# Register walk over doubled exit tables, last choice rows read by group, and batch 1's halves moved to VectorE in a fused alignment and mixture-of-experts kernel

## The chip, the cores and the metric

One Trainium2 chip, one core. The metric is the device time of one execution in microseconds; lower is better. Times given for a kernel are medians of several runs.

## The reference

The input x has 4 batches of 512 rows with 128 features; the context has 4 batches of 77 rows. Per batch the context is aligned to the normalised x by dynamic time warping, and each context row is added to the rows of x that its stretch of the path covers. Then follows a mixture of experts with a shared expert.

```
def _align_one(small, large):
    D = _pairwise_euclidean(small, large)      # 77 x 512
    R = _dtw_cost(D)                           # r = d + min(up, left, diag)
    i_idx, j_idx, valid = _backtrack(R, ...)   # from the last cell to the first
    contrib = small[i_idx] * valid[:, None]
    return zeros.at[j_idx].add(contrib)

x = x + vmap(_align_one)(ctx, layernorm(x))
# on layernorm(x): sigmoid gate, top 2 of 8 experts, gelu, a shared expert,
# each row divided by its largest absolute value
x = x + _L0_ffn_ref(layernorm(x), ...)
```

## The kernel before

The work of the five engines is written out by hand, each in a block of its own, with semaphores between them. It has these stages.

The cost recurrence of the alignment runs on VectorE over 92 skewed steps. Its choices (goes left, goes diagonally) are shipped in four parts to a scratch in DRAM (`ship`, L578) and read back as rows (`read_rows`, L480): 26 groups of 3 context rows a batch, one group in one partition. `READ_BOUNDS` cuts the groups into 0 to 16, 16 to 24 and 24 to 26. For the second and third cut SyncE reads batches 0 and 1 and ScalarE batches 2 and 3, one DMA a batch; all count on `rows_in`.

From the rows VectorE and ScalarE make exit tables (`aim`, `leave`, `lift`, L1373 to L1390): for each column in which a path can stand below a group of three rows, the column in which it leaves them (`exits[:, 0]`, the whole table), and the columns in between (`exits[:, 1]` and `exits[:, 2]`, the part tables). An entry is a 16-bit float whose bits hold the column twice, plus a low bit that tells of a diagonal step. The tables are written at the even places of `exits`.

The walk follows one path a batch down 26 groups (`walk`, L522, and VectorE's own copy of it, L1409): batch 0 on ScalarE, 1 on GpSimd, 2 on VectorE, 3 on PE. A hop is a register load of one entry at the present column, an AND that leaves the column bits (`bits & (2 * S - 2)`), and the address of the next load. Beside the hops each engine notes, for each group, the three columns in which the path met its rows (`meet`: a copy of three elements, on PE a matmul of three columns). Meeting starts at hop `LAG` = 14, behind `part_exits_ready`; what is left then is done after the last hop. In its own walk VectorE also issues the remaining table operations, at hops 1, 6, 8 and 10. It then multiplies the meetings out (L1442, L1444) and PE makes the bounds of each row's stretch.

The context rows are added on PE, the sums normalised (VectorE `first_stats`, `rest_stats`, `spread`; ScalarE `deviation`, `normalise`), turned on PE, and split into two 16-bit halves: `turned_high` on ScalarE and `turned_low` on VectorE for the turned rows; `high_rows` on ScalarE and a subtraction for the rows that are sent on (`row_hi`, `row_lo`). `BY_DVE` = 2: GpSimd makes the low halves of batches 0 and 1, VectorE those of 2 and 3. The gate's logits (`ask_gate`, `keep_logits`) lead over `squash`, `choose` and `count_rows` to the slots (`place_rows`), batch 0 first and batches 1 to 3 together.

GpSimd scatters the rows by expert into DRAM with indirect DMAs (`scatter`, L757): eight for batch 0, with the two halves of batch 1's low rows between them (`low_rows`, L771), sixteen for batches 1 and 2, then eight for batch 3. SyncE copies the halves to `row_and_place2`, from which the second place of each row is scattered. Meanwhile PE, ScalarE and VectorE do the shared expert. When the early scatters have landed, SyncE loads the sorted rows and the 23 expert tiles run, after which the results are read by token, scaled and stored.

Of the kernel before, what the change touches and what calls it, by code (L numbers as in the profile page):

```python
# [26 lines left out]
ALU = mybir.AluOpType  # L27
# [4 lines left out]
B, S, H = 4, 512, 128  # L32
SMALL = 77
TILES = B * S // P
TPB = S // P
# [7 lines left out]
PER = 3  # L43
# [5 lines left out]
LAG = 14  # L49
# [25 lines left out]
BY_DVE = 2  # L75
# [13 lines left out]
def build(nc, x, ctx_in, gate_w, gate_b, up_w, up_b, down_w, down_b, sw_up, sb_up, sw_down, sb_down, out):  # L89
    with ExitStack() as stack:  # L90
# [271 lines left out]
        stats2_ready = sem("stats2_ready")  # L362
        var2_ready = sem("var2_ready")
        sd2_ready = sem("sd2_ready")
        rstd2_ready = sem("rstd2_ready")
# [26 lines left out]
        row_lo_by_dve = sem("row_lo_by_dve")  # L392
        second_places = sem("second_places")
# [91 lines left out]

        def read_results(engine, k):
# [34 lines left out]

        def walk(engine, b, meet):  # L522
# [23 lines left out]
        def _(sp):  # L546
# [61 lines left out]
            for b in range(B):  # L608
                if b < BY_DVE:
                    sp.wait_ge(row_lo_by_pool, 1 + HALVES * b)  # L610
                else:
                    sp.wait_ge(row_lo_by_dve, b - BY_DVE + 1)
# [37 lines left out]
        def _(pool):  # L650
# [97 lines left out]
            pool.wait_ge(whole_exits_ready, 1)  # L748
# [10 lines left out]
            def scatter(k, t0, t1, done):  # L759
                for t in range(t0, t1):  # L760
                    if k and t % TPB == 0:
                        pool.wait_ge(second_in[t // TPB], 16)
                    elif TPB <= t < BY_DVE * TPB and t % PARTS == 0:
                        pool.wait_ge(row_lo_by_pool, (t - TPB) // PARTS + 2)
# [20 lines left out]
            pool.wait_ge(row_lo_by_dve, 1)  # L785
# [3 lines left out]
            pool.wait_ge(row_lo_by_dve, 2)  # L789
# [27 lines left out]
        def _(act):  # L817
# [945 lines left out]
```

## Time and profile before

| | us |
|---|---|
| median of 3 runs | 250.7 (249.65 to 251.21) |
| the profiled execution | 250.01 |
| its span in the trace | 248.3 |
| busy: PE / VectorE / ScalarE / GpSimd | 157.6 / 179.4 / 135.7 / 96.1 |

The span reaches from the first to the last instruction of the program that the profile holds. DVE is VectorE, ACT ScalarE, POOL GpSimd, SP SyncE; a q behind the name means the engine's sequencer, which issues DMAs, loads registers and computes addresses, none of which counts as busy. arena_a to arena_g are buffers that hold different tensors at different times.

### The profile page before, as it was taken

The numbers are of one execution on the slowest core, as the hardware profiler recorded it, in microseconds if no ns is written. First come the engines' busy times: TensorE is split into PE (matmuls) and PEld (weight loads), VectorE is DVE, ScalarE is ACT, GpSimd is POOL, SyncE is SP. The second block draws the span as 40 slices with busy tenths as digits, with TensorE's granted clock in tenths as the row PEclk, the third lists the DMA queues.
The fourth block names the chain that finished last, engine by engine and source line by source line (L and its number), as shares of the span: only waits on it lengthen the run. The fifth ranks groups of instructions, "written<-read, shape, count | busy, mean of one in ns | idle before, by whom it ended". The sixth has DMA issues, their size and how long they took to land.

```text
span 248.3 us, 5294 instructions
## 1 busy us (share of the span) xinstructions
PE 157.6 (63%) x1239; PEld 104.5 (42%) x1240; DVE 179.4 (72%) x944; ACT 135.7 (55%) x335; POOL 96.1 (39%) x162
## 2 busy tenths in 40 slices
PE   1394008999600001465639869459999999999980
PEld 0241003443200000364323323149999999977630
DVE  1873599999994682578869998019889899992066
ACT  4544005998000402347999869128888978881031
POOL 8700003000000002401178787773776687676020
PEclk9999556999955555555557999959999999999998
DMA  6103779913403000000111443162423323110725
GB/s 180 55 1 102 92 111 339 333 27 57 92 1 73 28 0 0 4 3 0 44 52 55 151 152 107 54 161 57 124 86 90 93 78 77 34 35 24 242 101 168
DMA packets 34355, 21.62 MB, mean 87 GB/s; under 512 B 15055, under 2 KB 30377, under 8 KB 34325
## 3 DMA queue, kind: packets, MB, share of 16 engines
q1 hardware_dynamic: 31078, 15.71, 25.0%
q0 software_dynamic: 2272, 4.24, 5.1%
q10 hardware_dynamic: 975, 1.33, 1.5%
q8 instruction: 12, 0.20, 0.4%
q14 instruction: 18, 0.15, 0.2%
HBM read 12.10 MB, written 8.57 MB: 83 GB/s over the span
## 4 chain that ended last, share of the span: by engine, by line
PE 37%; DVE 32%; issue 7%; POOL 7%; DMA 6%; ACT 6%; SPq 2%; DVEq 1%; ACTq 0%
PE bank L1154 7%; PE bank L1155 7%; PE bank L1156 7%; POOL sorted_dram L766 7%; DVE arena_b L1367 6%; DVE arena_c L1358 5%; DVE arena_f L1362 4%; DVE arena_c L1359 4%; PE bank L1110 2%; DVE arena_f L1369 2%; PE bank L1216 2%; PE bank L1051 2%; ACT x_sb L913 2%; PE bank L1087 2%; DMA ctx_sb<-in_ctx 2%
## 5 line engine op out<-in xcount | busy, mean ns | idle before, releaser
L804 POOL DMA_INDIRECT expert_dram<-arena_d,arena_f x39 | 41.2, 1057 | 19.2 <-issue 6.4
L987 ACT ACTIVATE arena_f<-bank,up_bias 128x256 f32<-128x256 f32 (+1 forms) x92 | 33.2, 446 | 3.3 <-PE bank L1156 2.0
L1154 PE MATMUL bank<-arena_a,up_hi 128*128 128x256 f16 (+2 forms) x108 | 30.5, 289 | 3.1 <-ACT x L902 2.2
L1155 PE MATMUL bank<-arena_a,up_hi 128*128 128x256 f16 (+2 forms) x108 | 30.3, 287 | 0.0
L1156 PE MATMUL bank<-arena_a,up_lo 128*128 128x256 f16 (+2 forms) x108 | 30.3, 287 | 0.0
L1683 DVE TENSOR_TENSOR arena_g<-arena_f,arena_d 128x512 f16<-128x512 f32 (+1 forms) x46 | 28.4, 617 | 1.6
L1154 PE MATMUL bank<-down_hi,arena_d 128*128 x156 | 28.4, 220 | 0.8 <-DVE arena_g L1683 0.8
L1156 PE MATMUL bank<-down_hi,arena_g 128*128 x156 | 27.8, 219 | 0.0
L1155 PE MATMUL bank<-down_lo,arena_d 128*128 x156 | 27.8, 219 | 0.0
L745 POOL COPY met_at<-arena_b 32x3 f16 (+1 forms) x26 | 4.0, 181 | 60.2 <-DVE arena_b L1427 55.8
L1087 PE MATMUL bank<-arena_b,minus_one 128*128 (+1 forms) x26 | 3.9, 184 | 36.2 <-issue 36.2
L1681 DVE CAST arena_d<-arena_f 128x512 f16<-128x512 f32 (+1 forms) x46 | 19.2, 418 | 6.3 <-ACT arena_f L987 6.1
L1367 DVE TENSOR_TENSOR_SCAN arena_b<-arena_c,arena_a 64x33 f32<-64x33 f32 x92 | 20.2, 219 | 4.7 <-DMA arena_a<-dist_dram 4.7
L766 POOL DMA_INDIRECT sorted_dram<-row_and_place,slot x16 | 17.1, 1072 | 10.9 <-DVE slot L1558 6.7
L766 POOL DMA_INDIRECT sorted_dram<-arena_c,slot x16 | 17.4, 1085 | 4.7 <-issue 4.6
L1087 PEld LDWEIGHTS bank<-arena_b,minus_one 128*128 128x128 f16 x26 | 2.7, 104 | 38.1 <-issue 37.9
L999 ACT ACTIVATE arena_d<-bank,arena_f 128x128 f32<-128x128 f32 x39 | 12.8, 368 | 8.1 <-PE bank L1156 6.9
L1154 PEld LDWEIGHTS bank<-down_hi,arena_d 128*128 128x128 f16 x156 | 15.2, 97 | 2.0 <-issue 1.3
L1359 DVE TENSOR_TENSOR arena_c<-arena_b 64x32 f32<-64x32 f32 x92 | 16.0, 174 | 0.0
L1362 DVE TENSOR_TENSOR arena_f<-arena_b,arena_c 64x32 f16<-64x32 f32 x91 | 16.0, 176 | 0.0
L1156 PEld LDWEIGHTS bank<-down_hi,arena_g 128*128 128x128 f16 x156 | 15.2, 98 | 0.0
L1155 PEld LDWEIGHTS bank<-down_lo,arena_d 128*128 128x128 f16 x156 | 15.2, 97 | 0.0
(297 smaller groups left out, 434.2 us busy)
## 6 DMA issues: line engine op xcount, KB each, us to landing
arena_f<-sorted_dram SPq DMA_DIRECT2D x16, 130.0 KB, 2.4
arena_d<-in_L_ffn_up_w SPq DMA_DIRECT2D x6, 256.0 KB, 5.7
arena_d<-in_L_ffn_down_w SPq DMA_DIRECT2D x5, 256.0 KB, 5.7
sorted_dram<-padding SPq DMA_DIRECT2D x9, 130.0 KB, 2.6
x_sb<-in_x SPq DMA_DIRECT2D x4, 256.0 KB, 4.8
arena_c<-row_and_place SPq DMA_DIRECT2D x4, 256.0 KB, 2.8
arena_b<-expert_dram SPq DMA_DIRECT2D x4, 256.0 KB, 4.5
arena_c<-expert_dram ACTq DMA_DIRECT2D x4, 256.0 KB, 6.3
```

The source lines that it names most:

```text
L766: pool.indirect_dma_start(out=sorted_dram.ap(), in_=src[:, t, :], in_offset=None, out_offset=bass.IndirectOffsetOnAxis(ap=slot[:, k, t:t + ...
L804: pool.indirect_dma_start(out=expert_dram.ap(), in_=y_row[:, j % Y_SLOTS, n, :], in_offset=None, out_offset=bass.IndirectOffsetOnAxis(ap=p ...
L987: last = act.activation(hid[:, k, m, cols], banks[UP_BANK + HALVES * k + m][:, cols], ACT.Gelu, bias=bias, scale=1.0 / WSCALE)
L999: last = act.activation(y_row[:, j % Y_SLOTS, n], results_of(j, n), ACT.Copy, scale=x_row[:, j % ROW_HOMES, n, H + 1:H + 2])
L1154: pe.matmul(o, a_hi, b_hi, start=start, stop=False)
L1155: pe.matmul(o, a_hi, b_lo, start=False, stop=False)
L1156: return pe.matmul(o, a_lo, b_hi, start=False, stop=stop)
L1359: dve.tensor_tensor(best[:, s, 1:W + 1], cost[:, s, 0:W], cost[:, s, 1:W + 1], ALU.min).then_inc(inputs_ready, 1)
L1362: dve.tensor_tensor(goes_left[:, s - 1], cost[:, s, 0:W], best[:, s - 1, 1:W + 1], ALU.is_lt).then_inc(compared, 1)
L1367: dve.tensor_tensor_scan(cost[:, s + 1, :], best[:, s, :], dsk[:, s, :], BIG, ALU.min, ALU.add).then_inc(cost_ready, 1)
L1681: dve.tensor_copy(hid_hi[:, k, m, cols], hid[:, k, m, cols]).then_inc(hid_hi_ready, 1)
L1683: dve.tensor_tensor(hid_lo[:, k, m, cols], hid[:, k, m, cols], hid_hi[:, k, m, cols], ALU.subtract).then_inc(hid_ready, 1)
```

## The change

The exit tables become doubled: VectorE copies every even place of a table to the odd place beside it (`both`), so that the bits of an entry, less those of the smallest entry (`FIRST_BITS`), are a valid place without the AND. The part tables' copies come at hops 8 and 16 of VectorE's walk, its other table operations at hops 1, 9, 11 and 13, and meeting starts at hop 18. The last two groups are read by one DMA a queue: SyncE reads the next to last group of all four batches, ScalarE the last. Batch 1's high and low halves are made by VectorE between its operations for the gate; ScalarE's `high_rows(1)` and GpSimd's `low_rows` go. Some semaphores are merged.

```diff
-LAG = 14
+LAG = 18
+FIRST_BITS = 0xE400
-BY_DVE = 2
+BY_DVE = 1
+        def read_group(engine, q):
+            engine.dma_start(row_plane[q::GROUP, :].rearrange("b (t c) -> b t c", t=PER),
+                             bass.AP(tensor=choice_dram,
+                                     offset=(PAD + PER * q - ABOVE) * CHOICE_PITCH + (B - 1) * 2 * S,
+                                     ap=[[BLOCKS * CHOICE_PITCH - 2 * S, B], [CHOICE_PITCH, PER], [1, 2 * S]])
+                             ).then_inc(rows_in, 16)
+        def next_word(engine, b, q, word):
+            bits = engine.alloc_register(f"exit{q}")
+            engine.reg_load(bits, exits[b * GROUP + q:b * GROUP + q + 1, 0, word].bitcast(mybir.dt.uint16))
+            return bass.ds(engine.snap(bits, min_val=FIRST_BITS, max_val=FIRST_BITS + 2 * S - 1) - FIRST_BITS, 1)
         def walk(engine, b, meet):
...
-                bits = engine.value_load(exits[b * GROUP + q:b * GROUP + q + 1, 0, word].bitcast(mybir.dt.uint16))
-                column = bits & (2 * S - 2)
-                word = bass.ds(column, 1)
-                at.append(bass.ds(column, 1))
+                word = next_word(engine, b, q, word)
+                at.append(word)
...
-            for k in (2, 3):
-                sp.wait_ge(choice_out[k], 16)
-                read_rows(sp, k, range(B // 2))
+            sp.wait_ge(choice_out[2], 16)
+            read_rows(sp, 2, range(B // 2))
+            sp.wait_ge(choice_out[3], 16)
+            read_group(sp, QS - 2)
...
-            def low_rows(t0):
-                t = slice(t0, t0 + PARTS)
-                pool.wait_ge(row_hi_ready, t0 // TPB + 1)
-                pool.tensor_tensor(row_lo[:, t], y2[:, t, :], row_hi[:, t], ALU.subtract).then_inc(row_lo_by_pool, 1)
...
-            scatter(1, 0, PARTS, early_scattered)
-            low_rows(TPB)
-            scatter(1, PARTS, TPB, early_scattered)
-            low_rows(TPB + PARTS)
+            scatter(1, 0, TPB, early_scattered)
             pool.wait_ge(slots_ready, TOP + 1)
+            pool.wait_ge(row_lo_by_dve, 1)
             scatter(0, TPB, 2 * TPB, early_scattered)
...
-            for k in (2, 3):
-                act.wait_ge(choice_out[k], 16)
-                read_rows(act, k, range(B // 2, B))
+            act.wait_ge(choice_out[2], 16)
+            read_rows(act, 2, range(B // 2, B))
+            act.wait_ge(choice_out[3], 16)
+            read_group(act, QS - 1)
...
-            act.wait_ge(whole_exits_ready, 1)
+            act.wait_ge(whole_exits_ready, 2)
...
-            high_rows(1)
             squash(1)
...
+            def both(k):
+                return dve.tensor_copy(exits[:, k, 1::2], exits[:, k, 0::2])
...
             lift(2, reach[1], exit_of[0], 5).then_inc(whole_exits_ready, 1)
+            dve.wait_ge(whole_exits_ready, 1)
+            both(0).then_inc(whole_exits_ready, 1)
...
+                if n == 8:
+                    dve.wait_ge(table_step, 10)
+                    both(2).then_inc(part_exits_ready, 1)
...
+                if n == LAG - 2:
+                    dve.wait_ge(table_step, 13)
+                    both(1).then_inc(part_exits_ready, 1)
...
-            for g in range(1, B):
-                turned_low(g)
-                ins = keep_logits(g)
-            ins.then_inc(logits_ready, 1)
+            turned_low(1)
+            dve.wait_ge(y2_ready, 2 * TPB)
+            dve.tensor_copy(row_hi[:, batch_tiles(1)], y2[:, batch_tiles(1), :]).then_inc(high_by_dve, 1)
+            keep_logits(1)
+            dve.wait_ge(high_by_dve, 1)
+            low_rows(1)
+            turned_low(2)
+            turned_low(3)
+            keep_logits(2)
+            keep_logits(3).then_inc(logits_ready, 1)
```

PE, one hop with its meeting, in the middle of the walk (TENSOR_LOAD is the register load, REGISTER_ALU the AND, ISA an address step), of before:

```order
L528 TENSOR_LOAD arena_b
L1087 ISA
L1087 MATMUL bank<-arena_b,minus_one 128x3
L528 REGISTER_ALU
L528 ISA
```

And of the changed kernel:

```order
L531 TENSOR_LOAD arena_b
L532 ISA
L1089 MATMUL bank<-arena_b,minus_one 128x3
L531 ISA
L531 TENSOR_LOAD arena_b
```

The AND is gone from every hop; the load, one address step for the next load and one for the meeting stay.

VectorE, from batch 0's slots to the choice of batches 1 to 3 (L1488 is `turned_low`, L1514 `keep_logits`, L1522 the first operation of `choose`), of before:

```order
L1558 TENSOR_REDUCE slot<-part 128x4 x2
L1481 RECIPROCAL rstd<-sd 128x4
L1483 SCALAR_TENSOR_TENSOR shift<-mv,rstd 128x4
L1488 TENSOR_TENSOR arena_a<-bank,arena_a 128x512
L1514 SCALAR_TENSOR_TENSOR logits<-bank,gate_b_sb 128x32
L1488 TENSOR_TENSOR arena_a<-bank,arena_a 128x512
L1514 SCALAR_TENSOR_TENSOR logits<-bank,gate_b_sb 128x32
L1488 TENSOR_TENSOR arena_a<-bank,arena_a 128x512
L1514 SCALAR_TENSOR_TENSOR logits<-bank,gate_b_sb 128x32
L1522 TENSOR_REDUCE top<-score 128x12
```

And of the changed kernel (L1499 is `turned_low`, L1601 the cast to batch 1's high half, L1574 `low_rows`, L1525 `keep_logits`):

```order
L1569 TENSOR_REDUCE slot<-part 128x4 x2
L1492 RECIPROCAL rstd<-sd 128x4
L1494 SCALAR_TENSOR_TENSOR shift<-mv,rstd 128x4
L1499 TENSOR_TENSOR arena_a<-bank,arena_a 128x512
L1601 CAST row_and_place<-x_sb 128x4x128
L1525 SCALAR_TENSOR_TENSOR logits<-bank,gate_b_sb 128x32
L1574 TENSOR_TENSOR row_and_place<-x_sb,row_and_place 128x4x128
L1499 TENSOR_TENSOR arena_a<-bank,arena_a 128x512 x2
L1525 SCALAR_TENSOR_TENSOR logits<-bank,gate_b_sb 128x32 x2
L1533 TENSOR_REDUCE top<-score 128x12
```

Two operations for batch 1 come in, and the subtractions of batches 2 and 3 now stand together ahead of both their logits.

GpSimd, the scatters (L766 the indirect DMAs, L774 `low_rows`), of before:

```order
L755 TENSOR_TENSOR row_and_place<-x_sb,row_and_place 128x4x128
L766 DMA sorted_dram<-row_and_place,slot 18688x130 x4
L766 DMA sorted_dram<-arena_c,slot 18688x130 x2
L774 TENSOR_TENSOR row_and_place<-x_sb,row_and_place 128x2x128
L766 DMA sorted_dram<-arena_c,slot 18688x130 x2
L774 TENSOR_TENSOR row_and_place<-x_sb,row_and_place 128x2x128
L766 DMA sorted_dram<-row_and_place,slot 18688x130 x8
```

And of the changed kernel (L775 the indirect DMAs):

```order
L766 TENSOR_TENSOR row_and_place<-x_sb,row_and_place 128x4x128
L775 DMA sorted_dram<-row_and_place,slot 18688x130 x4
L775 DMA sorted_dram<-arena_c,slot 18688x130 x4
L775 DMA sorted_dram<-row_and_place,slot 18688x130 x8
L775 DMA sorted_dram<-arena_c,slot 18688x130 x8
```

The two subtractions between and behind the first eight scatters are gone.

## Rows read from the trace of the kernel before

**Rows 1.** Windows: stretch, length, busy (count) PE, PEld, DVE, ACT, POOL, clock, DMA.
```profile
95.44:106.16 10.72, 3.93 (x26) 2.71 (x26) 3.59 (x27) 4.04 (x26) 3.98 (x26) 0.50 0.01 2
...
114.00:136.00 22.00, 13.39 (x88) 6.77 (x87) 17.51 (x75) 20.19 (x39) 11.26 (x12) 0.55 0.12 37
136.00:162.00 26.00, 18.20 (x81) 7.10 (x79) 17.59 (x56) 17.07 (x29) 20.51 (x19) 0.98 0.36 116
```

**Rows 2.** Chain that ended last, at the last choice rows: start us, us, what.
```profile
79.17 0.61 SPq L483
...
79.84 2.76 DMA arena_f<-choice_dram
```

**Rows 3.** Line L528, the walk: duration ns min/median/max, first and last start us.
```profile
L528 PEldq TENSOR_LOAD <-arena_b x25: 283/290/479, 89.1 to 103.8; - x25
...
L528 PEldq ALU_OP  x24: 32/32/42, 89.6 to 103.6; - x24
...
L528 PEldq FUSED_REGOPS  x24: 46/46/51, 89.7 to 103.6; - x24
```

**Rows 4.** Chain that ended last, behind one of VectorE's register loads.
```profile
90.64 0.03 issue
90.68 0.04 DVEq L1411
```

**Rows 5.** Timeline of the walk's end: start us, us, engine, line, operation, [idle before].
```profile
96.82 0.17 PE L1087 MATMUL bank<-arena_b,minus_one 128*128 128x3 f16 x1 [30.80 <-issue]
...
101.87 3.39 DVE L1432 COPY met_at<-arena_b 32x3 f16<-32x3 f16 x26 [6.44 <-issue]
...
104.19 1.93 PE L1087 MATMUL bank<-arena_b,minus_one 128*128 x15 [0.47 <-issue]
...
106.16 0.24 DVE L1444 TENSOR_TENSOR met_own<-bank,own_q 32x78 f32<-32x78 f32 x1 [0.63 <-PE bank L1087]
```

**Rows 6.** Timeline from batch 1's logits to the sigmoid of batches 1 to 3.
```profile
123.85 0.19 DVE L1514 SCALAR_TENSOR_TENSOR logits<-bank,gate_b_sb 128x32 f32<-128x32 f32 x1 [0.58 <-PE bank L1127]
...
124.77 0.69 DVE L1488 TENSOR_TENSOR arena_a<-bank,arena_a 128x512 f16<-128x512 f32 x1 [0.72 <-ACT arena_a L918]
...
125.31 0.62 ACT L923 ACTIVATE row_and_place<-x_sb 128x512 f16<-128x512 f32 x1
...
127.40 0.19 DVE L1514 SCALAR_TENSOR_TENSOR logits<-bank,gate_b_sb 128x32 f32<-128x32 f32 x1 [0.58 <-PE bank L1127]
...
127.63 0.28 ACT L928 ACTIVATE score<-logits 128x96 f32<-128x96 f32 x1 [0.40 <-DVE logits L1514]
```

**Rows 7.** Timeline of the first scatter and of the slots of batches 1 to 3.
```profile
123.29 1.22 POOL L766 DMA_INDIRECT sorted_dram<-row_and_place,slot  x1 [6.09 <-DVE slot L1558]
...
129.21 0.26 DVE L1529 SCALAR_TENSOR_TENSOR score<-pick,score 128x96 f32<-128x96 f32 x1
...
133.71 0.54 DVE L1551 TENSOR_TENSOR part<-pick,place 128x96 f32<-128x96 f32 x1
134.06 0.71 POOL L774 TENSOR_TENSOR row_and_place<-x_sb,row_and_place 128x256 f16<-128x256 f32 x1
134.16 0.73 DVE L1552 TENSOR_TENSOR part<-pick,place 128x96 f32<-128x96 f32 x1
...
135.33 1.47 POOL L766 DMA_INDIRECT sorted_dram<-row_and_place,slot  x1 [0.56 <-DVE slot L1558]
```

**Rows 8.** The last early scatter, PE's first expert rows (timeline), and a window behind them.
```profile
157.71 0.96 POOL L766 DMA_INDIRECT sorted_dram<-arena_c,slot  x1 [0.30 <-issue]
...
163.23 0.58 PE L1216 MATMUL bank<-ident,arena_f 128*128 128x128 f16 x4 [5.50 <-DMA arena_f<-sorted_dram]
...
164.60:168.00 3.40, 3.40 (x21) 2.67 (x22) 0.43 (x1) 1.55 (x4) 2.48 (x4) 0.50 0.59 164
```

**Rows 9.** Timeline: a scatter of the second block and VectorE's cast beside it.
```profile
137.10 1.47 POOL L766 DMA_INDIRECT sorted_dram<-row_and_place,slot  x1 [0.30 <-issue]
...
137.93 0.42 DVE L1594 CAST arena_b<-arena_c 128x512 f16<-128x512 f32 x1
```

More of the change, by code:

```diff
@@ L392, in build @@
         row_lo_by_dve = sem("row_lo_by_dve")
+        high_by_dve = sem("high_by_dve")
         second_places = sem("second_places")
@@ L609, in _ @@
                 if b < BY_DVE:
-                    sp.wait_ge(row_lo_by_pool, 1 + HALVES * b)
+                    sp.wait_ge(row_lo_by_pool, 1)
                 else:
@@ L1407, in _ @@
             at, word = [slice(0, 1)], slice(0, 1)
-            dve.wait_ge(whole_exits_ready, 1)
+            dve.wait_ge(whole_exits_ready, 2)
             for n in range(1, QS):
                 q = QS - n
-                bits = dve.value_load(exits[2 * GROUP + q:2 * GROUP + q + 1, 0, word].bitcast(mybir.dt.uint16))
-                column = bits & (2 * S - 2)
-                word = bass.ds(column, 1)
-                at.append(bass.ds(column, 1))
+                word = next_word(dve, 2, q, word)
+                at.append(word)
                 if n == 1:
@@ L1417, in _ @@
                     leave(1, reach[2]).then_inc(table_step, 1)
-                    leave(2, exit_of[2]).then_inc(part_exits_ready, 1)
-                if n == 6:
-                    dve.wait_ge(table_step, 9)
-                    dve.tensor_tensor(below, reach[2], lowered[2], ALU.add).then_inc(table_step, 1)
+                    leave(2, exit_of[2]).then_inc(table_step, 1)
                 if n == 8:
                     dve.wait_ge(table_step, 10)
+                    both(2).then_inc(part_exits_ready, 1)
+                if n == 9:
+                    dve.tensor_tensor(below, reach[2], lowered[2], ALU.add).then_inc(table_step, 1)
+                if n == 11:
+                    dve.wait_ge(table_step, 11)
                     dve.tensor_tensor(below[:, 1:S], below[:, 1:S], reach[2][:, 0:S - 1], ALU.max).then_inc(table_step, 1)
-                if n == 10:
-                    dve.wait_ge(table_step, 11)
+                if n == 13:
+                    dve.wait_ge(table_step, 12)
                     dve.tensor_tensor_scan(exit_of[1], stays[2], below, 0.0, ALU.mult, ALU.min
-                                           ).then_inc(part_exits_ready, 1)
+                                           ).then_inc(table_step, 1)
+                if n == LAG - 2:
+                    dve.wait_ge(table_step, 13)
+                    both(1).then_inc(part_exits_ready, 1)
             dve.wait_ge(part_exits_ready, PER - 1)
@@ L1471, in rest_stats @@
                     ins = dve.bn_stats(stats[:, t, :], summed(t))
-                ins.then_inc(stats2_ready, 1)
-                dve.wait_ge(stats2_ready, g + 1)
+                ins.then_inc(stats_ready, 1)
+                dve.wait_ge(stats_ready, B + g + 1)
                 for t in group_list(g):
@@ L1558, in place_rows, with low_rows @@
                         dve.tensor_reduce(slot[:, k, t], part[:, k, t], AX_X, ALU.add).then_inc(slots_ready, 1)
+            def low_rows(b):
+                if b > BY_DVE:
+                    dve.wait_ge(row_hi_ready, b)
+                dve.tensor_tensor(row_lo[:, batch_tiles(b)], y2[:, batch_tiles(b), :], row_hi[:, batch_tiles(b)],
+                                  ALU.subtract).then_inc(row_lo_by_dve, 1)
             hold(0)
@@ L1611, in _ @@
             shared_half(1)
-            low_rows(BY_DVE)
+            low_rows(BY_DVE + 1)
             shared_half(2)
@@ L1662, in _ @@
                               ).then_inc(columns_step, 1)
-            low_rows(BY_DVE + 1)
+            low_rows(BY_DVE + 2)
             shared_half(8)
```

24 lines of the change are left out of this document (8 added, 16 removed).

## The prediction

> **What bounds the kernel now.** I cut the span into stages first [rows 1]: no engine fills it, and what a change is worth is what it moves on the chain of its own stage. Between 95.44 and 106.16 us all four computing engines are busy for only 3.6 to 4.0 of 10.7 us: there the walk runs, a chain of dependent register loads that no busy column shows. Between 114 and 136 ScalarE (20.2 of 22.0 us) and VectorE (17.5) hand the work to each other. Between 136 and 162 GpSimd is the fullest (20.5 of 26.0): the scatters. Then I read the chain of waits around the last choice rows, the register operations by line, and the timeline of the other stages. The change has a piece in each of the three and one before the first; from 162 on nothing is edited.
>
> Below, instants are those of the trace of before; what an earlier step has won is carried along and added at the end.
>
> **1. The last choice rows.** SyncE issues reads at 79.17 and at 79.84, and the last lands 2.76 us after its issue, at 82.60 [rows 2]; the tables wait for it. With one read a queue the read at 79.17 is the last, so an issue of 0.67 us goes. The read that is left carries twice the rows (24 KB for 12 KB) and may land later. Bounds: 0 (the bytes of the pair set the landing) and 0.9 (the two queues also stop following each other on the same rows). I take 0.6.
>
> **2. The walk.** PE sets the end: its last meeting matmul ends at 106.12 and VectorE's product follows at 106.16, while VectorE's own copies are over at 101.87 + 3.39 = 105.26 [rows 5]. PE's first load starts at 89.1 and its first meeting at 96.82, after 14 loads: 0.55 us a hop. Of this the load is 0.290, the AND 0.032 and the fused address step 0.046 [rows 3]; the rest, 0.185, is three gaps of 0.06. So an AND and its gap cost 0.092 a hop. The address step now takes in the subtraction of the first bit pattern; that costs between nothing and another 0.032, and I take 0.01, a small share of a step that already does several operations in 0.046. Left: 0.083 by 25 hops = 2.07 us.
>
> Against that stand three costs. (a) The first doubling sits between the last table and the first load of every engine. A single-source pass over 128x512 took 0.42 us where it cast [rows 9]; with the handing-over I take 0.45. Ends: 0.2 (both sides are two bytes wide, half a cast) and 0.7 (the two-source pass of 128x512 that reads four bytes, at 124.77 [rows 6]). (b) The first meeting moves from the 14th to the 18th load. A meeting between hops costs PE 0.67 - 0.55 = 0.12 (twelve starts from 96.82 to 104.19), one in the tail (1.93 - 0.19) / 14 = 0.125 [rows 5]. Four that change places cost 0.03 at most. (c) The last doubling is in VectorE's queue at its 16th hop. VectorE's hops shorten by 0.04 + 0.03 - 0.01 = 0.06 [rows 4], to 0.44. It starts 0.5 us after the whole table, needs 7.0 for sixteen hops, 0.4 for a slow first one and the issues between, and 0.45 for the pass: 8.4. PE's 18th load is done at 0.6 + 18 x 0.47 = 9.1. So PE waits for nothing, with 0.7 us to spare; if that cover goes, each 0.1 us counts fully.
>
> PE then ends at 106.12 - 2.07 + 0.45 + 0.03 = 104.53. VectorE shares the start cost, gets 25 x 0.06 = 1.5 back and pays 0.1 for two more issues: copies over at 104.31, its first product, if as long as the second (0.24), at 104.55. The two are level: what PE might win beyond this VectorE would keep. ScalarE and GpSimd wait for the part tables as they do now and are done earlier. The stage wins 1.55 us.
>
> **3. VectorE makes batch 1's halves.** Before: logits 1 at 123.85 after an idle 0.58, subtraction 2 at 124.77 after an idle 0.72 (it waits for ScalarE), subtraction 3 only behind logits 2, logits 3 at 127.40, and ScalarE waits 0.40 us for it [rows 6]. After: the cast (0.42) fits into the first of the two idle times and the low rows (0.69) into the second; both are filled almost to the brim, so up to 0.1 may stick out. Subtraction 3 follows subtraction 2 at 125.45, ends at 126.13, PE answers 0.58 later, and logits 3 stand at 126.72 instead of 127.40. ScalarE loses its 0.62 us at 125.31, and its table load, 1.28 long, ends at 126.7, just ahead. The sigmoid comes 0.68 earlier, and with it all behind it up to the slots. I take 0.65.
>
> **4. GpSimd no longer subtracts.** Two passes of 0.7 us leave its queue, and something else with them. VectorE's two-source passes of 128x96 take 0.26 us at 129.21; the two in front of the slots, beside GpSimd's subtraction at 134.06, took 0.54 and 0.73 [rows 7]. At the usual pace the slots come 0.75 earlier still, and the ninth scatter, which they release at 135.33, at 133.93. GpSimd itself is through its first eight in time: from 123.29 on, at 0.96 + 0.30 a scatter [rows 7, 8], the ninth could start at 133.7. So this step adds 0.75 to step 3; for the first scatters beside the new cast I take off 0.05. Bounds: 0 (the slow passes have another cause) and 0.95 (the ninth starts at once).
>
> **5. What follows.** The last early scatter starts at 157.71; SyncE loads the first rows behind it, and PE has by then waited 5.50 us [rows 8]. PE's shared part moves up by steps 1 to 3 (2.8 us), the rows by 3.5. PE keeps waiting, 4.8 us, so the full 3.5 us arrive. After that the kernel runs as before.
>
> Sum: 0.6 + 1.55 + 0.65 + 0.7 = 3.5 us. The profiled execution took 250.01 us (span 248.3 and 1.7 around it), so 246.5. It lies 0.7 below the median of the runs, 250.7, from which the same sum gives 247.2. I forecast 246.8, between the two. The bounds of the unknown terms (reads 0 to 0.9, address step 0 to 0.032, doubling 0.2 to 0.7, step 4 0 to 0.95) span 245.8 to 248.9 for this case.
>
> **Rivals.** *The clock holds.* After the wait of 5.50 us PE runs its first expert tiles at a granted clock of 0.50, the lower of its two levels: from 164.6 to 168.0 it is busy for all 3.40 us [rows 8]. If the wait of 4.8 us is too short for the fall, that work takes half, 1.7 us less: 245.1. For it speaks that the wait is shorter; against it, that 4.8 is not much less than 5.5.
>
> *The scatters give it back.* From the ninth scatter's start at 135.33 to the start of the sixteenth behind it at 157.71 there are 22.4 us; fifteen steps at 1.26 would be 18.9. The other 3.5 us are in single long ones, as 1.47 beside VectorE's cast of 137.93 [rows 9] and 1.47 at 135.33. Now the block starts with nearly the same VectorE work still ahead, so more of it may fall beside the scatters, and one more cast stands beside the first eight. If half as much again is lost, 1.8 us go: 248.6. The Trainium skill (SBUF — State Buffer, section SBUF: two separate sides) has VectorE in its two-port modes and GpSimd shut each other out for a whole instruction, and the long scatter beside the cast, 1.47 us, agrees with that. By that rule a cast moved from ScalarE to VectorE is not free for GpSimd even where VectorE was idle.
>
> *Odd addresses.* The AND made every load start at an even column; the doubled table lets odd columns be loaded too. No load of before does this. If a load at an odd column is in truth two (0.290 us more [rows 3]) and every hop lands on one, 25 hops lose 7.2 us against the 3.5 won: 254.0. If half of them do, 250.4. From 0.14 us a hop on, the change is slower than before. For it speaks only that it is untried; against it, that every load already picks two bytes out of a row. That the AND stays in another form is excluded by the order of the instructions, shown above.
>
> **How the numbers follow.** A measurement of this kernel tells about 1% from no change, 2.5 us: 248.2 and 253.2. The forecast 0.56; the clock holds 0.16; the scatters give it back, alone or with a dear doubling, 0.22; odd addresses 0.06. Faster: nearly all of the first two and a good third of the third, which ends a little under or over the bound, 0.80. Same: the rest of the third and a third of the fourth, 0.16. Slower: 0.04. The range goes from 244.9, just under the clock's case, to 249.0, over the scatters' case, and leaves out the odd addresses and the edges.
>
> **What would show it.** Right: on both queues one read of the last rows behind the two long ones, landed near 82; on PE load and address step alternating with about 0.47 us a hop; VectorE's product about 2.1 us earlier than 106.16; no second idle time in front of logits 3; passes of 128x96 at 0.26 before the slots; the ninth scatter about 3.5 us earlier; the late part unchanged in length. Wrong: loads of 0.4 us or more; a doubling near 0.7; engines that wait for the part tables after PE's 18th load; scatters whose mean rises; or a late part that is longer.

## The result, and the profile after

| | median us | ratio to before, 95% interval |
|---|---|---|
| first set: before / changed | 250.94 / 248.23 (245.93 to 249.22) | 0.9879 [0.9838, 0.9920] |
| second set, with the experiments: before / changed | 251.56 / 247.55 (246.24 to 248.83) | 0.9822 [0.9774, 0.9869] |

The changed kernel is 2.7 us faster in the first set and 4.0 in the second; 3.5 was forecast. The ratios leave out an execution that took over 1.5% longer than the fastest of its kernel. The first set's profiled execution took 248.13 us with a span of 246.2. I cut both spans at the same instants, each the start or end of one instruction in the trace, and did so with every later trace, because the two ends of the program, which nobody edited, differ from execution to execution by more than the terms under dispute. The stages, in us:

| | last choice write issued at | to the whole table's end | to VectorE's product behind PE's meetings | to the last sigmoid | to the ninth scatter | to the last early scatter | to the end |
|---|---|---|---|---|---|---|---|
| before | 77.01 | 11.92 | 17.23 | 21.47 | 7.70 | 22.38 | 90.57 |
| changed | 78.00 | 11.68 | 16.05 | 20.79 | 6.93 | 21.49 | 91.25 |
| changed, second trace | 78.28 | 11.74 | 16.05 | 20.79 | 6.94 | 22.39 | 90.74 |
| before, PE kept busy | 77.75 | 11.69 | 17.25 | 21.47 | 7.70 | 22.06 | 89.56 |
| before with the walk alone | 77.98 | 11.90 | 16.04 | 21.48 | 7.70 | 23.28 | 90.80 |
| before with the halves alone | 77.80 | 11.95 | 17.25 | 20.79 | 6.94 | 22.36 | 92.31 |
| changed, reads undone | 77.00 | 11.80 | 16.05 | 20.77 | 6.93 | 22.66 | 89.98 |

The three columns in the middle hold the walk, the halves and the slots, and they repeat to 0.02 us. The column before them holds the reads; there the traces with one read (11.68, 11.74) and with two (11.69 to 11.95) overlap. The first column and the last two hold nothing of the change, and but for the extra matmuls of "PE kept busy" nothing is edited there; still they vary by 1.3, 1.8 and 2.8 us among these seven.

**Reads.** The chain that ended last, of the changed kernel, at the last choice rows (start us, us, what; compare [rows 2]):

```profile
78.00 0.60 SPq L592
...
80.14 3.21 DMA arena_f<-choice_dram
```

One read stands behind the two long ones, as forecast, issued 2.14 us after the last choice write; but it lands 3.21 us later, where the last of the smaller reads took 2.76.

**Walk.** Registers of the new walk on PE (duration ns min/median/max, first and last start; compare [rows 3]):

```profile
L531 PEldq TENSOR_LOAD <-arena_b x25: 285/289/485, 90.3 to 102.6; - x25
...
L531 PEldq FUSED_REGOPS  x7: 52/52/52, 98.9 to 102.5; - x7
```

```profile
L532 PEldq FUSED_REGOPS  x24: 53/53/59, 90.9 to 102.9; - x24
...
L532 PEldq MOVE  x1: 33/33/33, 98.8 to 98.8; - x1
```

The AND is gone, loads are as long as before (median 289 for 290; behind the first none takes over 308, before 306), so odd columns show no cost, though the trace does not tell which loads stood at one, and the address step grew from 46 to 53 ns. Timeline of the same stretch, VectorE and PE (start us, us, engine, line, operation, [idle before]; compare [rows 5]):

```profile
88.45 1.23 DVE L1384 TENSOR_TENSOR_SCAN arena_b<-arena_c 128x512 f16<-128x512 f16 x1
89.71 0.45 DVE L1397 COPY arena_b<-arena_b 128x512 f16<-128x512 f16 x1
...
97.86 0.45 DVE L1397 COPY arena_b<-arena_b 128x512 f16<-128x512 f16 x1 [0.15 <-DVE arena_b L1435]
101.76 0.30 DVE L1443 COPY met_at<-arena_b 32x3 f16<-32x3 f16 x2 [3.45 <-issue]
102.38 3.06 DVE L1443 COPY met_at<-arena_b 32x3 f16 x24 [0.32 <-issue]
105.48 0.24 DVE L1453 TENSOR_TENSOR met_own<-met_at,own_q 96x78 f32<-96x78 f16 x1
105.73 0.24 DVE L1455 TENSOR_TENSOR met_own<-bank,own_q 32x78 f32<-32x78 f32 x1
```

```profile
98.90 0.17 PE L1089 MATMUL bank<-arena_b,minus_one 128*128 128x3 f16 x1 [30.77 <-DVE arena_b L1397]
99.48 0.19 PE L1089 MATMUL bank<-arena_b,minus_one 128*128 x1 [0.42 <-issue]
...
103.06 2.49 PE L1089 MATMUL bank<-arena_b,minus_one 128*128 x19 [0.43 <-issue]
```

The first row is the whole table's end, 89.68. The doubling takes 0.45. The last one is over at 98.31, before PE's first meeting at 98.90; that the profile names it for PE's idle 30.77 us only means that it was the last semaphore to come: the register rows above put PE's MOVE in front of that meeting at 98.8, so PE was at its loads until then. PE ends at 105.55 and VectorE's own copies at 105.44, level as forecast; but VectorE's first product is over at 105.72 and holds the second, 0.18 behind PE (0.04 before).

**Halves and slots.** Batch 1's halves on VectorE and the sigmoid on ScalarE (compare [rows 6]):

```profile
122.76 0.42 DVE L1601 CAST row_and_place<-x_sb 128x512 f16<-128x512 f32 x1
...
123.53 0.68 DVE L1574 TENSOR_TENSOR row_and_place<-x_sb,row_and_place 128x512 f16<-128x512 f32 x1
...
124.35 1.37 DVE L1499 TENSOR_TENSOR arena_a<-bank,arena_a 128x512 f16<-128x512 f32 x2
```

```profile
125.64 0.18 DVE L1525 SCALAR_TENSOR_TENSOR logits<-bank,gate_b_sb 128x32 f32<-128x32 f32 x1
126.29 0.19 DVE L1525 SCALAR_TENSOR_TENSOR logits<-bank,gate_b_sb 128x32 f32<-128x32 f32 x1 [0.48 <-PE bank L1129]
```

```profile
126.52 0.28 ACT L931 ACTIVATE score<-logits 128x96 f32<-128x96 f32 x1 [0.22 <-DVE logits L1525]
```

Subtractions 2 and 3 stand back to back (x2), and between them and logits 3 one wait for PE is left where there were two. The passes before the slots, and the scatter that they release (compare [rows 7]):

```profile
132.59 0.26 DVE L1562 TENSOR_TENSOR part<-pick,place 128x96 f32<-128x96 f32 x1
132.76 0.25 DVE L1563 TENSOR_TENSOR part<-pick,place 128x96 f32<-128x96 f32 x1
```

```profile
133.45 1.44 POOL L775 DMA_INDIRECT sorted_dram<-row_and_place,slot  x1 [0.34 <-DVE slot L1569]
```

They are back at 0.26 from 0.54 and 0.73. Two earlier passes of 128x96, beside GpSimd's first subtraction, are back at 0.26 as well, from 0.62 each (130.47 and 131.12 before). These two win nothing: PE's rank matmuls, which read what comes of them, stand in its queue behind six matmuls of the shared part, and VectorE now waits 0.96 us for them where it waited 0.28. Then PE's wait for the first expert rows, and a window of the work behind it (columns as in [rows 1]; compare [rows 8]):

```profile
160.31 0.38 PE L1218 MATMUL bank<-ident,arena_f 128*128 128x128 f16 x4 [4.09 <-DMA arena_f<-sorted_dram]
161.59 0.40 PE L1218 MATMUL bank<-ident,arena_f 128*128 128x128 f16 x2 [0.89 <-DMA arena_f<-sorted_dram]
```

```profile
161.59:167.49 5.90, 5.90 (x32) 4.45 (x33) 2.87 (x6) 3.12 (x7) 3.50 (x4) 0.50 0.43 123
```

PE starts its second tile 2.99 us earlier than before (161.59 for 164.58), but works 5.90 us at a granted clock of 0.50, the lower of its two levels, where it worked 3.45 before. That, and the 0.99 by which the program was late before its first edited instruction, were the two things that the first trace left to settle.

### The profile page after: what moved, and what is told of

Read it like the earlier page. It is cut to its first block, busy times and chain, and to the rows that moved or that the text cites. A ratio compares the mean times of both kernels' runs of the same rounds, so it can differ in the third digit from the quotient of the medians.

```text
span 246.2 us, 5204 instructions
## 1 busy us (share of the span) xinstructions
PE 161.0 (65%) x1239; PEld 106.2 (43%) x1240; DVE 180.5 (73%) x949; ACT 135.0 (55%) x334; POOL 93.7 (38%) x160
## 3 DMA queue, kind: packets, MB, share of 16 engines
HBM read 12.10 MB, written 8.57 MB: 84 GB/s over the span
## 4 chain that ended last, share of the span: by engine, by line
PE 37%; DVE 32%; POOL 7%; DMA 6%; ACT 6%; issue 5%; DVEq 4%; SPq 1%; ACTq 0%
PE bank L1156 8%; PE bank L1157 7%; PE bank L1158 7%; POOL sorted_dram L775 7%; DVE arena_b L1369 6%; DVE arena_c L1360 5%; DVE arena_f L1364 4%; DVE arena_c L1361 4%; DVEq L531 3%; PE bank L1112 2%; DVE arena_f L1371 2%; PE bank L1299 2%; PE bank L1053 2%; PE bank L1218 2%; PE bank L1055 2%
## 5 line engine op out<-in xcount | busy, mean ns | idle before, releaser
L1156 PE MATMUL bank<-arena_a,up_hi 128*128 128x256 f16 (+2 forms) x108 | 31.3, 296 | 3.0 <-ACT x L905 2.2
L1157 PE MATMUL bank<-arena_a,up_hi 128*128 128x256 f16 (+2 forms) x108 | 31.2, 294 | 0.0
L1158 PE MATMUL bank<-arena_a,up_lo 128*128 128x256 f16 (+2 forms) x108 | 30.9, 292 | 0.0
L775 POOL DMA_INDIRECT sorted_dram<-row_and_place,slot x16 | 16.6, 1035 | 10.7 <-DVE slot L1569 6.4
L775 POOL DMA_INDIRECT sorted_dram<-arena_c,slot x16 | 17.1, 1068 | 4.9 <-issue 4.9
```

Of the source, the lines that this page charges most:

```text
L775: pool.indirect_dma_start(out=sorted_dram.ap(), in_=src[:, t, :], in_offset=None, out_offset=bass.IndirectOffsetOnAxis(ap=slot[:, k, t:t + ...
L1156: pe.matmul(o, a_hi, b_hi, start=start, stop=False)
L1157: pe.matmul(o, a_hi, b_lo, start=False, stop=False)
L1158: return pe.matmul(o, a_lo, b_hi, start=False, stop=stop)
```

## The experiments

Each ratio is to the kernel before as it ran in the same set; its median was 251.58, 251.56 and 251.17 in the three sets.

**The same kernel again.** 

> The changed kernel itself, for a second trace beside the others. From the last early scatter's start to the end the first trace of it took 91.25 us, with 5.9 us of expert work at a granted clock of 0.50; from the ninth to that scatter 21.49 us. Theory F: where the clock falls and rises against the program, and which scatters meet a VectorE pass, differ from execution to execution and are no part of the change: this trace has another early part (last choice write issued between 76.6 and 78.1), a scatter block of 22.6 or so, and between 2.6 and 6 us of expert work at 0.50; the stages between, from the whole table to the sigmoid, agree with the first trace within 0.05 us. Rival G: the short scatter block and the long low stretch belong to the change: 21.5 and 5.9 again.

Stages in the table: the three edited ones agree to 0.01 us, the early part is later still (78.28, a little outside what was expected), the scatter block is 22.39, not 21.49, and PE is at 0.50 for 3.95 us of expert work, not 5.9. So the short block and the long stretch were that execution's. Theory F stands.

**Each piece alone.** The walk's edits on the kernel before (doubled tables, `next_word`, LAG 18, the waits for 2):

> The kernel before with the walk's edits alone: doubled tables, no AND, meetings from hop 18. From the end of the whole table to VectorE's product behind PE's last meeting: 17.23 in the kernel before, 16.05 in the changed one. Theory: the walk's edits make all of that, 16.0 to 16.1 here, and move everything behind it by 1.2 us; the ninth scatter, 29.17 behind that product before, stays at 29.1 to 29.2; ratio 0.994 to 0.996. Rival: the part tables' doublings or the shorter hops cost something later that the first trace hides: 28.9 or less or 29.5 or more from product to ninth scatter.

Ratio 0.9957 [0.9925, 0.9989]. Table to product 16.04, product to ninth scatter 29.18: the walk makes all of its stage and costs nothing behind it.

The halves' edits on the kernel before (`BY_DVE = 1`, cast and subtraction on VectorE, none on GpSimd):

> The kernel before with the move of batch 1's halves to VectorE alone. Whole table to product stays 17.2. Product to last sigmoid 20.8 (before 21.47), sigmoid to ninth scatter 6.93 (before 7.70): 1.45 us together. Theory: what follows is the same block of scatters in a new alignment, 21.5 to 23.3 long (before 22.1 to 22.4), so 0.5 to 2.1 us arrive, ratio 0.991 to 0.998. Rival: the subtraction beside the first scatters lengthens them and the block grows to over 23.5: nothing arrives.

Ratio 0.9905 [0.9870, 0.9940], 2.4 us, a little past the expected 0.991, with 20.79 and 6.94 in the two stages, 1.45 us together; the block of scatters, 22.36, is as long as before. The time moved by more than the stages; the interval's lower end (1.5 us) reaches them, and the rest is left open.

**The reads.** Two edits of the changed kernel: the padding write held back, and the old reads for the last rows.

```diff
+            sp.wait_ge(rows_in, 16 * (B * (len(READ_BOUNDS) - 2) + 2))
             pad(slice(PAD_ROW, PAD_ROW + ET))
```

> The changed kernel with SyncE's padding write (130 KB, issued right behind the last choice rows) held back until all choice rows have landed. Before, the last rows landed 5.59 us after the last choice write was issued, now 5.35: 0.24 won of the 0.6 forecast, and the read itself lands 3.21 us after its issue (before 2.76). Theory D, the padding's packets, which now follow the last read at once, share the DMA engines with it: the read lands 2.7 to 2.9 us after its issue, 4.9 to 5.0 after the last choice write, and the tables start 0.35 to 0.5 us earlier. Rival E, one read of 24 KB takes longer than two of 12 KB by itself: 3.1 to 3.3 us again, nothing won.

```diff
-            read_group(sp, QS - 2)
+            read_rows(sp, 3, range(B // 2))
...
-            read_group(act, QS - 1)
+            read_rows(act, 3, range(B // 2, B))
```

> The changed kernel with the last choice rows read as before, two reads of 12 KB a queue. If the read term is real (0.24 us by the two traces) the last rows land 5.55 to 5.65 us after the last choice write was issued, and the kernel is 0.1 to 0.4 us slower than the changed one; if the term is nothing but the scatter between executions, they land at 5.3 to 5.4.

With the padding away the read landed 3.27 us after its issue: theory D falls. (Ratio 0.9833 [0.9801, 0.9866].) With the old reads the chain reads

```profile
77.00 0.60 SPq L592
...
79.83 2.64 DMA arena_f<-choice_dram
```

that is 5.47 us after the last choice write, between what the two theories expected, and the time, 0.9829 [0.9798, 0.9860], is not above the changed kernel's. Over all traces: five with two reads land 2.53 to 2.79 after the last issue, 5.52 after the choice write in the mean (5.35 to 5.61); nine with one read land 3.04 to 3.27 after it, 5.35 in the mean (5.18 to 5.41). The issue of 0.69 is saved each time, and 0.52 of it is given back by a later landing. So theory E is what is left once the padding is excluded; whether it is the bytes, the four batches in one transfer or the long reads just ahead was not taken apart.

**The terms of the walk.** An AND put back into every hop:

```diff
-            return bass.ds(engine.snap(bits, min_val=FIRST_BITS, max_val=FIRST_BITS + 2 * S - 1) - FIRST_BITS, 1)
+            return bass.ds(bits & (2 * S - 1), 1)
```

> The changed kernel with an AND left in every hop of every engine (it masks the loaded word with 1023 and takes the place of the subtraction that is folded into the address step). By the forecast an AND and its gap cost 0.083 us a hop net of the dearer address step; by the two traces of the change PE's hops fell from 0.553 to 0.476. Theory: PE's 18 hops up to its first meeting take 9.9 to 10.0 us (8.58 without the AND), its 25 hops 1.8 to 2.1 more; from the end of the whole table to VectorE's product behind PE's last meeting 17.7 to 18.2 (16.05), ratio to before 0.988 to 0.994. Rival: most of the shorter hop comes from something else (the table's state, the register allocation), and that stretch stays under 16.8.

Registers and timeline of this run, PE and then VectorE's second product:

```profile
L530 PEldq ALU_OP  x24: 32/32/42, 89.4 to 102.8; - x24
...
L530 PEldq FUSED_REGOPS  x24: 46/46/51, 89.5 to 102.9; - x24
```

```profile
98.78 0.17 PE L1088 MATMUL bank<-arena_b,minus_one 128*128 128x3 f16 x1 [33.02 <-issue]
...
103.46 2.40 PE L1088 MATMUL bank<-arena_b,minus_one 128*128 x19 [0.48 <-issue]
```

```profile
105.90 0.24 DVE L1454 TENSOR_TENSOR met_own<-bank,own_q 32x78 f32<-32x78 f32 x1 [0.55 <-PE bank L1088]
```

The whole table ended at 88.20 here, so the stage is 17.70 (16.05 without the AND), PE's end 17.66 (15.87): 1.79 us, 0.072 a hop. Ratio 0.9902 [0.9870, 0.9933]. The theory holds; the forecast's 0.083 was a little large.

The first doubling made twice, with every engine's wait raised by one (this run and the next two are one execution each):

```diff
             both(0).then_inc(whole_exits_ready, 1)
+            dve.wait_ge(whole_exits_ready, 2)
+            both(0).then_inc(whole_exits_ready, 1)
```

> The changed kernel with the first doubling made twice, the second behind a wait for the first and all engines waiting for the second. Theory: it stands on every engine's path, with 0.45 for the pass and some 0.05 for the handing-over, so that stretch grows from 16.05 to 16.5 to 16.6. Rival: part of it is hidden, 16.3 or less.

The stage took 16.51: 0.46 more, all on the path.

`LAG = 16` for 18:

> The changed kernel with meetings from hop 16 and the last doubling behind VectorE's 14th hop. Theory (the forecast's steps b and c): a meeting costs the same between hops as in the tail and nobody waits for the part tables; whole table to product 15.9 to 16.2 (16.05). Rival: PE comes to its first meeting before the last doubling is out and waits for it, 16.3 or more; or the later meetings of LAG 18 cost something, 15.8 or less.

The whole table ended at 88.61; VectorE and PE of this run:

```profile
95.41 1.23 DVE L1435 TENSOR_TENSOR_SCAN arena_b<-arena_c 128x512 f16<-128x512 f16 x1 [0.53 <-DVE arena_c L1432]
96.67 0.45 DVE L1397 COPY arena_b<-arena_b 128x512 f16<-128x512 f16 x1
101.42 0.30 DVE L1443 COPY met_at<-arena_b 32x3 f16<-32x3 f16 x2 [4.30 <-issue]
...
105.13 0.24 DVE L1453 TENSOR_TENSOR met_own<-met_at,own_q 96x78 f32<-96x78 f16 x1
```

```profile
97.18 0.19 PE L1089 MATMUL bank<-arena_b,minus_one 128*128 128x3 f16 x1 [30.97 <-DVE arena_b L1397]
```

16.77, so the theory falls and the rival's first half holds, with more behind it. PE's first meeting stands 0.06 behind the last doubling's end (97.12), and 8.57 behind the whole table, where sixteen hops at the changed kernel's pace would have brought it to about 8.3: it waited some 0.3. VectorE loses more: its doubling, in its queue behind hop 14, stands right behind the scan that it waits for, and the register loads queued behind it wait as well. It comes at 8.06 after the whole table with 14 hops done; in the changed kernel at 8.18 with 16. Two hops of 0.43 and the copies are late by 0.7, and VectorE closes the stage. The position at LAG 18 is not free of choice: two hops earlier costs 0.72 us.

**GpSimd beside VectorE.** Two subtractions of the old size put back on GpSimd, on data that nobody uses:

```diff
-            scatter(1, 0, TPB, early_scattered)
+            scatter(1, 0, TPB - 1, early_scattered)
+            pool.tensor_tensor(idle_low[:], idle_src[:], idle_half[:], ALU.subtract).then_inc(idle_done, 1)
+            pool.wait_ge(idle_done, 3)
+            pool.tensor_tensor(idle_low[:], idle_src[:], idle_half[:], ALU.subtract)
+            scatter(1, TPB - 1, TPB, early_scattered)
```

> The changed kernel with two subtractions of 128x256 on GpSimd behind its seventh scatter, of zeros into a buffer that nothing reads; they stand at about 131.9 and 132.6 in the changed kernel's time, the second beside VectorE's two passes of 128x96 in front of the slots. Theory: GpSimd's two-operand pass and VectorE's exclude each other, the two passes go from 0.26 to 0.5 to 0.75 each, and the first reduction of the slots stands 0.5 to 1.0 later behind the last sigmoid (6.41 in the changed kernel). Rival: VectorE's slow passes of before had another cause (PE's late ranks, the order of waits): they stay at 0.26 and 6.4.

VectorE and GpSimd of this run:

```profile
131.24 0.49 DVE L1569 TENSOR_TENSOR first_row<-first_row,running 128x8 f32<-128x8 f32 x1
131.66 0.33 DVE L1571 TENSOR_TENSOR place<-first_row,offset 128x96 f32<-128x96 f32 x1
132.02 0.54 DVE L1573 TENSOR_TENSOR part<-pick,place 128x96 f32<-128x96 f32 x1
132.49 0.24 DVE L1574 TENSOR_TENSOR part<-pick,place 128x96 f32<-128x96 f32 x1
```

```profile
131.01 0.69 POOL L791 TENSOR_TENSOR idle_low<-idle_src,idle_half 128x256 f16<-128x256 f32 x1
131.78 0.67 POOL L793 TENSOR_TENSOR idle_low<-idle_src,idle_half 128x256 f16<-128x256 f32 x1
```

The theory holds, though only one of the two passes of 128x96 met a subtraction. The pass of 128x8, 0.16 in the changed kernel, starts behind GpSimd's first subtraction and ends at 131.73, just after it (131.70); the first pass of 128x96 meets the second one and takes 0.54, ending at 132.56 (GpSimd: 132.45); the pass behind it, with GpSimd through, takes 0.24. The slots' first reduction came 7.00 behind the sigmoid instead of 6.41. The Trainium skill (SBUF — State Buffer, section SBUF: two separate sides) has a VectorE pass with two SBUF inputs and a GpSimd operation that reads SBUF take their common ports for a whole instruction, the later one waiting; the two stretched passes agree. The pass between them (131.66, 0.33 as in the changed kernel) overlaps GpSimd's second subtraction by 0.21, and neither of the two is longer for it.

**The clock behind PE's wait.** Extra matmuls in front of the first expert rows, in three runs (17 in the changed one, 23 in the one before, and 18 of which 12 wait for the last early scatter):

```diff
             pe.wait_ge(gatesT_ready, 1)
+            for n in range(17):
+                pe.matmul(banks[SPARE_BANK][:], ident16[:], up_hi[:, 0:S], start=True, stop=True)
```

> The changed kernel with 17 extra matmuls of 128x512 on PE between the shared part and the first expert rows (0.215 us each by the shared part's own pace, 3.7 us, in a wait of 4.09 us); they write a bank that the first expert tile overwrites. Theory A, the change's late part gives back what its earlier rows won because PE runs 5.9 us of expert work at a granted clock of 0.50 (before: 3.45 us): with PE busy in the wait the clock stays at 1.00 through 161 to 167 us, the expert work of that stretch takes half, and the kernel is 2.0 to 2.9 us faster than the changed one, ratio to before 0.976 to 0.981. Rival B, the late part is set by row loads, ScalarE or VectorE and not by PE's clock: the rows of 161 to 167 us show the clock at 1.00, yet PE waits, and the time moves by less than 0.8 us (ratio 0.985 or more). Rival C, the clock falls all the same at the same place: no change.

> The kernel before with 23 such extra matmuls (4.95 us of its wait of 5.50 us). Theory A: it runs 3.45 us of expert work at 0.50, so it wins about 1.7 us, ratio 0.993; and the changed kernel with its own extra matmuls stands 3.5 to 4.3 us below this one, more than the 3.0 by which the two kernels differ as they are. Rival B: under 0.5 us, and the difference between the two stays 3.0.

> The changed kernel with 18 extra matmuls on PE before the first expert rows, the first 6 behind the shared part and the other 12 only once the last early scatter has landed, so that they reach up to the rows in every execution. Theory A: the clock stays at 1.00 until the end of the expert part; 1.3 to 3.0 us less than the changed kernel, ratio to before 0.972 to 0.980. Rival C: with short holes left in the wait the clock falls as in the run with 17 extra matmuls at once, and the time is that of the changed kernel, 0.983 to 0.988.

| | ratio to before, 95% interval | from PE's second tile to the end, profiled execution | expert work at 0.50 |
|---|---|---|---|
| changed, as it is (two traces) | 0.9822 [0.9774, 0.9869] | 84.61 and 83.68 | 5.90 and 3.95 |
| before, kept busy | 0.9918 [0.9886, 0.9950] | 82.75 (before 83.70) | none |
| changed, 17 at once | 0.9785 [0.9744, 0.9826] | 84.03 | 2.99 |
| changed, following the scatters | 0.9826 [0.9770, 0.9882] | 85.25 | none |

On the kernel before theory A's number came: 2.1 us (1.3 to 2.9) for 1.7 expected, though its profiled execution shows only 0.95 of it behind the second tile.

On the changed kernel, with 17 at once, the ratio is where theory A put it (0.976 to 0.981), but its interval overlaps that of the changed kernel. The profiled execution does not show why. It is the slowest of the six (249.01; the others took 244.73 to 248.06), it had a scatter block of 23.29, so the rows came 2.95 us after the extra matmuls, and the clock fell after all. The two kernels with extra matmuls differ by 3.3 us, between theory A's 3.5 to 4.3 and its rival's 3.0.

With the matmuls tied to the scatters the clock held in the profiled execution, and yet the ratio is that of the changed kernel; of theory A's 0.972 to 0.980 the interval just reaches the upper part. The times do not follow the clock either: of the six executions, those of 245.87, 246.04 and 249.33 us had a mean granted clock of 0.825, 0.837 and 0.836. The last of them is the profiled one; its late part is the longest of all fourteen traces, though its expert work ran at 1.00 throughout. PE's wait, a window, and the chain behind it, of that run:

```profile
157.97 2.76 PE L1271 MATMUL bank<-up_hi,ident 128*128 128x512 f16 x12 [0.69 <-DMA sorted_dram<-arena_c,slot]
161.00 0.40 PE L1218 MATMUL bank<-ident,arena_f 128*128 128x128 f16 x4 [0.27 <-DMA arena_f<-sorted_dram]
```

```profile
162.17:168.90 6.73, 6.46 (x73) 5.57 (x74) 4.46 (x9) 5.18 (x13) 3.74 (x4) 1.00 0.39 110
```

```profile
165.86 4.50 DMA sorted_dram<-arena_c,slot
171.15 2.22 DMA arena_f<-sorted_dram
173.42 0.40 PE bank L1218 x4
```

PE runs its first tiles at 1.00, then stands in front of a tile whose rows hang on GpSimd's last late scatter: issued at 165.86, landed 4.50 us later, loaded by 173.4, 11.25 us behind the second tile. In the first trace of the changed kernel, with 5.9 us at 0.50, the same tile came at 11.68. So in this execution most of what the held clock won was waited away for the late scatters, as rival B has it.

The last late scatter landed after 4.50 us here and after 3.48 in the kernel before with PE kept busy, the two traces in which the clock held; in the other twelve it took 2.27 to 2.74. Whether the faster PE delays that landing was not tried. So for the changed kernel theory A is not shown; the one trace with a held clock speaks for rival B, and the ratios do not decide between them. Why the kernel before gained all the same is open.

## Why the prediction came out as it did

The forecast of 246.8 lies 1.4 under the first median and 0.75 under the second, and both lie inside its range. The first median also lies at the forecast's own bound for a faster kernel, 248.2. By its steps:

1. **Last choice rows: forecast 0.6, measured 0.17.** The step that failed. The issue of 0.69 went as stated, but the read of 24 KB lands 0.52 later; the forecast named the possibility and charged 0.07 for it (0.6 taken of the 0.67 saved). Near its lower bound of 0 the term would have been right.
2. **Walk: forecast 1.55, measured 1.18 to 1.19.** The mechanism holds, the size was 0.37 too large. The hops won 1.79, not 2.07 (0.072 a hop: the address step grew by 0.007, so the AND and its gap were worth 0.079, not 0.092). The doubling cost 0.46 to 0.49, not 0.45. And "level" was not free: PE and VectorE end together, so VectorE's first product now holds back the second by 0.14. VectorE's copies are 0.29 longer in all than before (3.68 for 3.39), through the hole of 0.32 behind the second of them, for which the profile names nothing; the walk with the AND, whose copies run without one, and the LAG 16 rows put it with the new form of the hop. PE waited for no part table, with 0.6 to spare by the first trace (98.31 to 98.90); LAG 16 showed how thin that is.
3. **Halves: forecast 0.65, measured 0.68.** Right, with the idle times filled as described.
4. **GpSimd's subtractions: forecast 0.70, measured 0.77**, and the cause, argued then from two slow rows, is now shown by putting a subtraction back: one stretched pass of 128x8 and one of 128x96 put the slots 0.59 later. Of the four slow passes of before the forecast counted the two that mattered; why the other two would win nothing it did not say.
5. **What follows, "the late part unchanged".** In ten traces with both walk and halves the block from the ninth to the last early scatter took 21.4 to 23.3 us, 22.3 in the mean; in four others 22.1 to 23.3, 22.5. From there to the end 90.0 to 91.9 against 89.6 to 92.3. No loss and no gain that belongs to the change. PE's wait shrank to 4.09 instead of 4.8 in the first trace because that execution's block was short (in the second, with a block of 22.39, it was 5.32).

The steps as measured sum to 2.8 us (0.17 + 1.19 + 0.68 + 0.77), against 3.5 forecast, and 2.7 and 4.0 measured; the two pieces alone took 1.1 and 2.4 off, 3.5 together. So the total does not decide between 2.8 and 3.5; the stages do. That the second set comes near the forecast, and that the pieces add up to 3.5, is luck as far as the stages show (1.19 and 1.45 for the pieces); what the totals hold beyond them stays open.

Of the rivals, "the clock holds" did not come: the clock fell behind PE's wait in both traces of the changed kernel. "The scatters give it back" is refuted as a loss that belongs to the change. Its example was read too narrowly: the scatter of 137.10, put down to the cast of 137.93, also starts 0.04 us behind a VectorE subtraction with two inputs (137.06, 0.69 long), and pairs of that kind are what the last section shows. "Odd addresses" did not come: loads take 289 ns.

## What to carry to other kernels

Cut every trace at the same instants before comparing two spans: here the unedited ends moved by up to 2.8 us between executions, and only the stages, which repeat to 0.02, show which term was mis-sized. When two reads become one, charge the longer landing of the larger one against the issue saved. When two engines are forecast to end level, look at what the later one still has to do in order, and at who is queued behind an instruction that waits: a table operation put two hops too early into the queue of a register walk cost 0.72 us.

## What the runs showed of the hardware that was not expected

**Which of two engines gets in first seems to decide a microsecond.** The same pair of instructions, VectorE's subtraction and a scatter that starts 0.05 us behind it, in the first trace of the changed kernel and in the one with the reads undone:

```profile
143.02 0.77 DVE L1621 TENSOR_TENSOR arena_g<-arena_g,arena_b 128x512 f16<-128x512 f32 x1
143.07 0.96 POOL L775 DMA_INDIRECT sorted_dram<-row_and_place,slot  x1 [0.30 <-issue]
```

```profile
142.12 0.69 DVE L1621 TENSOR_TENSOR arena_g<-arena_g,arena_b 128x512 f16<-128x512 f32 x1
142.17 1.48 POOL L775 DMA_INDIRECT sorted_dram<-row_and_place,slot  x1 [0.30 <-issue]
```

Once the subtraction is stretched by 0.08 and the scatter has its usual 0.96; once the subtraction is as ever and the scatter takes 1.48, and the next one 2.86 (2.21 at most in the other trace). With the same offset to 0.01 us the block comes out at 21.49 or 22.66. The two traces of the changed kernel part in the same way at the block's second scatter: beside a subtraction of 0.73 it takes 0.96 (135.19, first trace), beside one of 0.69 it takes 1.50 (135.55, second), and the blocks end at 21.49 and 22.39. So one kernel has several times. That it turns on which engine gets in first is inferred from which of the two is longer.

**The early part varies with the moment at which PE speeds up.** Pairs of the same matmuls in the chain, first of the kernel before, then of the changed one:

```profile
12.79 1.71 PE bank L1051 x2
14.49 0.89 PE bank L1053 x2
```

```profile
14.10 1.71 PE bank L1055 x2
...
17.90 0.86 PE bank L1055 x2
```

Nothing is edited here. In one execution a pair takes half as long from 14.49 us on, in the other still the whole at 14.10 and half at 17.90, with pairs of other lengths between. Over fourteen traces of all the kernels the last choice write is issued between 76.55 and 78.28: by 77.10 in the five whose last matmul of over 0.6 us ends before 15.1 us, from 77.75 on in the four in which it ends behind 17.0. What sets that moment the rows do not say: the granted clock reads 1.00 on both sides of it (10.00 to 14.40 and 14.50 to 17.20 us of the kernel before).
